# Cross-pair products of the final batch block: a third layout, with GpSimd adding up the products

### What does this kernel compute?

```python
# e: (2048, 32, 64), 32 embeddings gathered for each example; W: (496, 64, 64), one matrix per pair of fields
idx_i, idx_j = np.triu_indices(32, k=1)
left = jnp.einsum('bpd,pde->bpe', e[:, idx_i], W)
z = jnp.sum(left * e[:, idx_j], axis=-1)                 # (2048, 496)
h = jnp.concatenate([z, dense_ctx], axis=1)              # (2048, 512)
h = jnp.maximum(h @ W_top1 + b_top1, 0.0)                # 512 -> 512
h = jnp.maximum(h @ W_top2 + b_top2, 0.0)                # 512 -> 256
y = h @ W_top3                                           # 256 -> 1
```

### What does the change do?

In the final block the 32 near steps of x pairs 4 to 11 with 12 to 15, and their 16 rounds, are replaced by 32 *mirror* steps. A mirror step takes one x pair m of 4 to 11 and one group of 128 examples, which stand on partitions: TensorE multiplies them with the matrices of (m, 12) to (m, 15), VectorE multiplies the 1024 columns with the rows of x pairs 12 to 15 as gathered, and GpSimd folds the products of two steps in halves (64 columns to 32, 16, ... 1), in six levels, seven instructions in all, into `cz`. The buffers are `raw` and the part of `x` that holds pairs 0 to 3. A new transpose of `cz`, `second`, three steps before the block's end, and a copy by ScalarE make the second chunk of `z`. The gathers of pairs 12 to 15 go to the `kept` buffer of the block before. In the first 17 cross steps of the final block VectorE sums 8 of the 16 segments rather than 4. The order of near steps, of transposes and of weight columns changes in all blocks, since pairs 12 to 15 among themselves now come last, and in the final three blocks a transpose is taken in early only when its rows landed 7 us before in the model.

```diff
-ACT_SEGS = [12, 12, 12, 12, 12]
+ACT_SEGS = 12
+EARLY_SEGS = 8
+LAST = BLOCKS - 1
+HELD = PAIRS - KEPT
+MIRRORS = [(m, s) for m in range(KEPT, HELD) for s in range(SUBS[LAST])]
...
+NEAR_OF = [[p for p in range(len(NEAR)) if t < LAST or not MIRRORED <= p < LATE] for t in range(BLOCKS)]
+STEPS = [NEARS[t] + CROSSES[t] + (len(MIRRORS) if t == LAST else 0) for t in range(BLOCKS)]
...
+MSLOTS = 4
+MIRROR_FROM = 32
+EARLY = 17
...
+def act_segs(t, k):
+    return EARLY_SEGS if t == LAST and k < EARLY else ACT_SEGS
...
-            due = far * (NEARS - 7) < (near - 7) * CROSSES[t]
+            if t < LAST:
+                due, can_mirror = far * (NEARS[t] - 7) < (near - 7) * CROSSES[t], False
+            else:
+                due = far * (MIRROR_FROM - 7) < (i - 7) * EARLY if i < MIRROR_FROM else \
+                    (far - EARLY) * (STEPS[t] - MIRROR_FROM - 8) < (i - MIRROR_FROM) * (CROSSES[t] - EARLY)
+                can_mirror = mirror < len(MIRRORS) and len(turned) > t * PAIRS + HELD and \
+                    len(landed) == BLOCKS * PAIRS and pe > landed[-1] + 1 and \
+                    mirror * (STEPS[t] - 8 - MIRROR_FROM) < (i - MIRROR_FROM) * len(MIRRORS)
...
+            folds = 0
+            for k in range(0, len(MIRRORS), 2):
+                m, s = MIRRORS[k]
+                pool.wait_ge(prods_ready, MIRROR_DONE[k + 1])
+                v = mprods_of_two(k).rearrange("p (e n) -> p e n", n=D)
+                n = D // 2
+                while n > 1:
+                    nc.gpsimd.tensor_tensor(v[:, :, 0:n], v[:, :, 0:n], v[:, :, n:2 * n], ALU.add).then_inc(folded, 1)
+                    folds += 1
+                    pool.wait_ge(folded, folds)
+                    n //= 2
+                for a in range(2):
...
+                    last = nc.gpsimd.tensor_tensor(to[:, :, q, :, c:c + 2], half[:, :, :, :, 0], half[:, :, :, :, 1],
+                                                   ALU.add)
+                last.then_inc(mirror_summed, 1)
...
+            def mirror(t, k):                                   # TensorE
+                (m, s), u = MIRRORS[k], MIRROR_DONE[k] - 1
+                c = CHUNK_COL[HELD - 1]
+                pe.wait_ge(x_ready, t * PAIRS + m + 1)
+                pe.wait_ge(prods_ready, u - RING + 1)
+                cols = slice(m * BANK + s * P, m * BANK + (s + 1) * P)
+                weights = w[:, c:c + 4 * HELD_STEP].rearrange("p (k n) -> p k n", k=4)
+                c = NEAR_COL[MIRRORED + m - KEPT] - c
+                for a, half in ((0, low), (1, high)):
+                    last = nc.tensor.matmul(left_bank(u, a, BANK).rearrange("p (k n) -> p k n", k=4), x[half, cols],
+                                            weights[half, :, c:c + P], start=True, stop=True)
+                last.then_inc(left_ready, 1)
...
+            def second():
+                side_free()
+                pe.wait_ge(mirror_summed, len(MIRRORS) // 2)
+                for v in range(SUBS[LAST]):
+                    last = nc.tensor.transpose(side[:, v * P:(v + 1) * P],
+                                               cz[:, 2 * BANK + v * P:2 * BANK + (v + 1) * P], ident[:, :])
+                last.then_inc(second_turned, 1)
...
+            def mirror(t, k):                                   # VectorE
+                (m, s), u = MIRRORS[k], MIRROR_DONE[k] - 1
...
+                if k >= MSLOTS:
+                    dve.wait_ge(mirror_summed, (k - MSLOTS) // 2 + 1)
+                dve.wait_ge(left_ready, u + 1)
+                nc.vector.tensor_tensor(mprods(k).rearrange("p (a n) -> p a n", a=2), left_both(u, BANK),
+                                        held_rows(s).rearrange("p (a n) -> p a n", a=1).to_broadcast([P, 2, BANK]),
+                                        ALU.mult).then_inc(prods_ready, 1)
```

More of the change, by code:

```diff
@@ L32 @@
 SEGS = 2 * 2 * KEPT
-ACT_SEGS = [12, 12, 12, 12, 12]
+ACT_SEGS = 12
+EARLY_SEGS = 8
 CROSSES = [(PAIRS - KEPT) * s for s in SUBS]
-NEAR, GROUP = [], []
+LAST = BLOCKS - 1
+HELD = PAIRS - KEPT
+MIRRORS = [(m, s) for m in range(KEPT, HELD) for s in range(SUBS[LAST])]
+NEAR, GROUP, late = [], [], []
 for n in range(1, PAIRS):
-    more = [(m, n) for m in (range(n) if n < KEPT else range(KEPT, n))]
-    if n == PAIRS - 1 or n % 4 == 1 and n > 1:
-        more.append((None, 3 if n == PAIRS - 1 else n // 4 - 1))
+    more = [(m, n) for m in (range(n) if n < KEPT else range(KEPT, min(n, HELD)))]
+    if n == HELD - 1:
+        more, late = more[:3], more[3:]
+    if n > HELD:
+        late += [(m, n) for m in range(HELD, n)]
+    if n == HELD + 1:
+        late.append((None, 2))
+    if n % 4 == 1 and 1 < n < HELD:
+        more.append((None, n // 4 - 1))
     NEAR += more
     GROUP += [n] * len(more)
-NEARS = len(NEAR)
-OWN_AT = [NEAR.index((None, g)) for g in range(4)]
-STEPS = [NEARS + c for c in CROSSES]
+LATE = len(NEAR)
+NEAR += late + [(None, 3)]
+GROUP += [PAIRS - 1] * (len(NEAR) - LATE)
+MIRRORED = LATE - 32
+assert all(NEAR[MIRRORED + 8 * k + m - KEPT] == (m, HELD + k) for k in range(4) for m in range(KEPT, HELD))
+NEAR_OF = [[p for p in range(len(NEAR)) if t < LAST or not MIRRORED <= p < LATE] for t in range(BLOCKS)]
+NEARS = [len(steps) for steps in NEAR_OF]
+OWN_AT = [[steps.index(NEAR.index((None, g))) for g in range(4)] for steps in NEAR_OF]
+STEPS = [NEARS[t] + CROSSES[t] + (len(MIRRORS) if t == LAST else 0) for t in range(BLOCKS)]
 START = [sum(STEPS[:t]) for t in range(BLOCKS + 1)]
+NSTART = [sum(NEARS[:t]) for t in range(BLOCKS + 1)]
 CSTART = [sum(CROSSES[:t]) for t in range(BLOCKS + 1)]
@@ L58 @@
         col += KEPT_COLS
-    for p in range(NEARS):
+    for p in range(LATE):
         if GROUP[p] == n:
@@ L63 @@
 CHUNK_COL.append(col)
+for p in range(LATE, len(NEAR)):
+    NEAR_COL.append(col)
+    col += P
+CHUNK_COL.append(col)
+HELD_STEP = CHUNK_COL[HELD] - CHUNK_COL[HELD - 1]
+assert all(NEAR_COL[p + 8] - NEAR_COL[p] == HELD_STEP for p in range(MIRRORED, LATE - 8))
 RING = 3
@@ L68, with row_of @@
 RAWS = 4
-ROUNDS = NEARS // 2
+MSLOTS = 4
+MIRROR_FROM = 32
+EARLY = 17
 BURST = 4
-BURSTS = NEARS // BURST
-CHUNK_ROUNDS = [16, 16, 6]
-SUMMED = len(CHUNK_ROUNDS)
+ROUNDS = [n // 2 for n in NEARS]
+RSTART = [sum(ROUNDS[:t]) for t in range(BLOCKS + 1)]
+BURSTS = [n // BURST for n in NEARS]
+SUMMED = 3
 CHUNKS = SUMMED + 1
-CHUNK_END = [sum(CHUNK_ROUNDS[:c + 1]) for c in range(SUMMED)]
+def row_of(p):
+    return p // 2 // 16, p // 2 % 16
+CHUNK_END = [[sum(row_of(steps[2 * r])[0] <= c for r in range(ROUNDS[t])) for c in range(SUMMED)]
+             for t, steps in enumerate(NEAR_OF)]
+SUMMED_DONE = [[t * SUMMED + c + 1 - (t == LAST and c > 0) for c in range(SUMMED)] for t in range(BLOCKS)]
 DENSE = 16
 DENSE_ROW = P - DENSE
-CROSS_ROWS = [r for r in range(DENSE_ROW) if r % 32 >= 2 * CHUNK_ROUNDS[-1]]
+CROSS_ROWS = [r for r in range(DENSE_ROW) if r % 32 >= 2 * (row_of(len(NEAR) - 1)[1] + 1)]
 Z_ORDER = [0, 1, 3, 2]
@@ L92 @@
 FIRST_LAYER = [TOPS[t] + H1 // P * PARTS[t] for t in range(BLOCKS)]
-def chunk_of(r):
-    c = next(c for c in range(SUMMED) if r < CHUNK_END[c])
-    return c, r - (CHUNK_END[c] - CHUNK_ROUNDS[c])
+def act_segs(t, k):
+    return EARLY_SEGS if t == LAST and k < EARLY else ACT_SEGS
 def schedule():
-    order, turns, pieces, cross, sums, waiting = [], {}, {}, {}, {}, 0
+    order, turns, pieces, cross, sums, waiting, reduce = [], {}, {}, {}, {}, 0, 0
     pool, pe, dve, act = 4.0, 0.0, 0.0, 0.0
-    turned, landed, left_done, acc_done, to_sum = [], [], [], [], []
+    turned, landed, left_done, acc_done, to_sum, folded = [], [], [], [], [], []
+    crossed_at = [0] * BLOCKS
     def land(g):
@@ L112, in land @@
         t, n = divmod(g, PAIRS)
-        if n >= KEPT:
+        if t == LAST and n == HELD:
+            pool = max(pool, crossed_at[t - 1])
+        elif n >= KEPT and (t < LAST or n < HELD):
             r = t * (PAIRS - KEPT) + n - KEPT - RAWS
@@ L141, in schedule @@
         order.append(here)
-        near, far, todo = 0, 0, list(PIECES[t - 1]) if t else []
+        near, far, mirror, todo = 0, 0, 0, list(PIECES[t - 1]) if t else []
         crossed = t == 0
-        spread = (BURSTS - 1) / len(todo) if len(todo) > H1 // P + MLPS else 0
+        spread = (BURSTS[t] - 1) / len(todo) if len(todo) > H1 // P + MLPS else 0
         last, since = {}, -9
-        reduce = (64 * (SEGS - ACT_SEGS[t]) + 150) / 960
+        last_near = {}
+        for j, p in enumerate(NEAR_OF[t]):
+            for n in range(4 * NEAR[p][1], 4 * NEAR[p][1] + 4) if NEAR[p][0] is None else NEAR[p]:
+                last_near[n] = j
         def make(where):
@@ L157, in may_turn @@
                 return False
+            ahead = 1 if t < 2 else 7
             if g // PAIRS == t:
-                return pe > landed[g] + 1
+                return pe > landed[g] + ahead
             n = g % PAIRS
-            free = near > OWN_AT[0] if n < KEPT else near == NEARS or near > NEAR.index((n, PAIRS - 1)) \
-                if n < PAIRS - 1 else False
```

(87 more changed lines are left out.)

131 lines of the change are left out of this document (89 added, 42 removed).

### What does the profiler show before the change?

The page is one execution under the profiler, slowest core; times in us unless marked ns, Lnnn a source line. Parts: engine busy times, 40 slices in busy tenths (PEclk is TensorE's granted clock), DMA queues, the critical chain, the costliest instruction groups (busy, mean ns, idle before and its releaser), DMA issues.

```text
span 809.3 us, 16402 instructions
## 1 busy us (share of the span) xinstructions
PE 771.9 (95%) x4592; PEld 323.7 (40%) x4592; DVE 643.4 (79%) x765; ACT 621.7 (77%) x4756; POOL 483.5 (60%) x516
## 2 busy tenths in 40 slices
PE   2888879999999999999999999999999999999998
PEld 1455434434434333333334443343333443434333
DVE  1577577899987778999987878889978878898960
ACT  1556395898948769999867969789885869889782
POOL 6777777777777777777777777777377740000000
PEclk9999999999999999999999999999999999999999
DMA  4761211112122121111122121112022110001000
GB/s 132 232 228 34 47 47 28 47 28 48 27 55 53 27 53 28 29 41 41 28 53 54 28 53 27 28 35 49 10 54 53 27 43 2 1 2 29 0 2 1
DMA packets 27292, 36.46 MB, mean 45 GB/s; under 512 B 10592, under 2 KB 13840, under 8 KB 27072
## 3 DMA queue, kind: packets, MB, share of 16 engines
q0 software_dynamic: 16384, 16.81, 9.2%
q1 hardware_dynamic: 10528, 18.50, 7.7%
q10 hardware_dynamic: 288, 0.10, 0.1%
HBM read 26.97 MB, written 0.01 MB: 33 GB/s over the span
## 4 chain that ended last, share of the span: by engine, by line
PE 86%; DVE 6%; ACT 4%; issue 2%; POOL 1%; DMA 1%; DVEq 0%; POOLq 0%; ACTq 0%
PE left L519 29%; PE left L533 20%; PE z_sum L550 17%; PE side L574 6%; PE side L497 4%; ACT cprods L675 4%; DVE cprods L772 3%; PE side L578 3%; PE left L510 2%; PE left L574 2%; DVE prods L763 2%; PE left L578 1%; PE left L520 1%; POOL kept L462 1%; DMA raw<-in_tbl,idx 1%
## 5 line engine op out<-in xcount | busy, mean ns | idle before, releaser
L675 ACT ACTIVATE cprods<-cprods 128x64 f32<-128x64 f32 x2304 | 551.7, 245 | 30.2 <-DVE cprods L772 30.1
L462 POOL DMA_INDIRECT raw<-in_tbl,idx x384 | 362.4, 944 | 132.5 <-issue 114.7
L675 ACT ACTIVATION_READ_ACCUMULATOR cprods<-cprods 128x1 f32 x2304 | 440.3, 191 | 0.0
L763 DVE TENSOR_TENSOR prods<-left,x 128x1024 f32<-128x1024 f32 (+2 forms) x360 | 351.9, 1004 | 79.1 <-PE left L520 70.6
L519 PE MATMUL left<-x,w 64*128 64x512 f32 (+2 forms) x720 | 307.8, 529 | 7.5 <-DVE cprods L772 6.6
L520 PE MATMUL left<-x,w 64*128 64x512 f32 (+2 forms) x720 | 308.1, 530 | 0.0
L772 DVE TENSOR_TENSOR cprods<-left,kept 128x1024 f32<-128x1024 f32 x192 | 233.6, 1218 | 55.2 <-PE left L534 50.7
L533 PE MATMUL left<-w,x 64*128 64x512 f32 x384 | 205.8, 619 | 5.9 <-DVE cprods L772 4.1
L534 PE MATMUL left<-w,x 64*128 64x512 f32 x384 | 206.4, 620 | 0.0
L519 PEld LDWEIGHTS left<-x,w 64*128 64x128 f32 x720 | 118.6, 189 | 162.8 <-issue 88.6
L550 PE MATMUL z_sum<-prods,sel 128*32 128x512 f32 (+2 forms) x1520 | 150.8, 515 | 0.0
(11 more groups left out here) (36 smaller groups left out, 250.0 us busy)
## 6 DMA issues: line engine op xcount, KB each, us to landing
raw<-in_tbl,idx POOLq DMA_INDIRECT x384
mixed<-x SPq DMA_DIRECT2D x48, 128.0 KB
kept<-in_tbl,idx POOLq DMA_INDIRECT x128, 2.4
w<-in_w_pairs SPq DMA_DIRECT2D x2, 896.0 KB
mixed<-x SPq DMA_DIRECT2D x16, 96.0 KB
w<-in_w_pairs SPq DMA_DIRECT2D x2, 640.0 KB, 3.8
w<-in_w_pairs SPq DMA_DIRECT2D x1, 1024.0 KB, 7.1
w<-in_w_top SPq DMA_DIRECT2D x1, 1024.0 KB
```

The lines of the kernel that those rows point to most:

```text
L462: pool.indirect_dma_start(rows, None, tables[2 * n + h], bass.IndirectOffsetOnAxis(ap=idx[:, i:i + 1], axis=0),).then_inc(landed, 16)
L675: last = nc.scalar.activation(one, one, ACT.Copy, accum_out=cz[:, c:c + 1])
L763: nc.vector.tensor_tensor(prods_both(q, wide), left_both(u, wide), by, ALU.mult).then_inc(prods_ready, 1)
```

### How long did it take before?

| | before |
|---|---|
| time, median of 3 | 811.43 us |
| profiled execution: its time, its span | 811.13 us, 809.3 us |
| TensorE (PE) busy | 771.9 us, 95% |
| VectorE (DVE) busy | 643.4 us, 79% |
| ScalarE (ACT) busy | 621.7 us, 77% |
| GpSimd (POOL) busy | 483.5 us, 60% |
| share of the chain that ended last: PE, DVE, ACT | 86%, 6%, 4% |
| VectorE multiply of 1024 columns, mean of one | 1217 to 1218 ns |
| ScalarE sum of one segment of 64 (ACTIVATE part), mean of one | 245 ns |

### Faster or slower?

New time over old: 0.9955, so close to no change.

The changed kernel takes 807.43 us (median of 5 runs, 806.64 to 808.49) where the kernel before takes 811.13 us in the same comparison (5 runs): 3.7 us less, ratio 0.9955, 95% interval 0.9942 to 0.9968. The profiled execution has a span of 806.2 us against 809.3 us. The range held the time, near its upper end; the gain is 3.7 us where 8.9 us was forecast.

The account below looks back on a forecast made before the run. TensorE was taken to bound the final block, VectorE next: demands of 168 and 163 us, not gapless, gave a block of 173 us, 9 us less than before. Predicted 802.5 us, range 797 to 809.

Parts of the forecast that it names:

- What TensorE is spared: Final block: 16 rounds less, 14.8 us; new transpose returns about half a microsecond; TensorE's demand falls from 182 to some 168 us.
- VectorE's and ScalarE's load: Final block: four more segments in 17 cross steps bring VectorE to 162.7 us; ScalarE loses 68 segments, 16.7 us.
- at that share the block takes 178 us, at 97% it takes 168. I take 173 us: Final block's length from VectorE's busy share, 91% at its best stretch before; 173 us is 9 us less than before.
- the feared loss: Final block: folds of 9.1 us make VectorE, then TensorE wait; time about 828 us; slower in all: 0.11.
- Tail and other blocks: The tail after the final block's steps and the other blocks were to stay within a microsecond or so.

### Why was the prediction right in direction and wrong in size?

**The main cause of the measured outcome.** The change spares TensorE 14.8 us of rounds in the final block, and 12.3 us of it come back, because TensorE's steps stretch while it waits for VectorE to empty a pair of banks. VectorE was already close behind. In the kernel before, with nothing changed but 13 us of TensorE's late rounds taken out, the time fell by only 4.0 us, about as much as by the whole change (3.7 us); with some 16 us of VectorE's late multiplies taken out too, it fell by 12.6 us, and with those alone by 1.0 us, which is not distinguishable from nothing. In the changed kernel, with half of each mirror multiply left out, the steps shrank by 6.5 us and the time by 6.6 us. GpSimd held up neither engine. Of the growth, 5.9 us lie in the first 32 steps, which the change packs with 17 cross steps, of 8 sums on VectorE each. There TensorE stands idle while VectorE is busy throughout (1.13 and 1.09 of 2 us against 2.00, from 618 to 622 us). This part of the block takes 52.7 us rather than 48.8, so a share of the loss comes with how the change loads these steps; what a looser order would bring was not tried.

**What TensorE is spared: right.** The forecast took 16 rounds at 1.85 us for two, 14.8 us. Measured on TensorE's sequence in the final block, the rounds went from 35.2 to 20.4 us. The new transpose of four tiles took 0.59 us, as estimated. A mirror step does cost TensorE what a near step did: where nothing holds it up, its two halves follow at 0.43 us as well.

**VectorE's and ScalarE's load: right.** 162.7 us were forecast for VectorE; it is busy 162.6 us from the block's first to its last multiply (157.9 before). ScalarE fell from 150.9 to 137.7 us in the same count. That VectorE takes 8 rather than 4 of the 16 segments of the 17 early cross steps is a need while these steps stand so close together: with the old split put back in the changed kernel the time rose by 9.2 us to 816.6 us, with 11.4 us of waits of VectorE for ScalarE.

**The step that failed: "at that share the block takes 178 us, at 97% it takes 168. I take 173 us".** "That share" is 91%, read from one stretch before the change; the step is the term for how much of the block VectorE can fill once TensorE is relieved. 173 us mean a share of 94% over the whole block; measured, the steps take 178.8 us (181.5 before) and VectorE is busy for 91% of them. The pessimistic end of the forecast's own pair, 178 us, was the right one. The 91% was read from the last stretch, 31.06 of 34 us, which runs on behind the last multiply at 782.35 us; up to there it is 30.08 of 32.35 us, 93%:

```profile
750.00:782.35 32.35, 32.34 (x190) 12.10 (x190) 30.08 (x33) 28.46 (x234) 0.00 (x0) 1.00 0.00 1
```

So towards the block's end little room was left even before the change. The changed kernel reaches 87, 91, 95 and 92% in the four parts of the block: 94% is possible for some 40 us, but not over the whole block. VectorE idles for about a microsecond behind a piece of MLP work on TensorE, and TensorE idles for about one where three sums of VectorE, or a few multiplies at 1.13 us against TensorE's 0.86 us a step, fill the three pairs of banks; neither gives its idle time back. Two engines at an estimated 168 and 163 us of work took 179 us together, where the forecast let them take 173. That the 91% of a wrongly bounded stretch comes out as the average of the block is a coincidence.

**Not one engine's fault.** In the changed kernel, 17 us less for VectorE brought 6.6 us, and 9.4 us less for TensorE brought 5.8 us. Each is the limit a part of the time. That a deeper ring of banks would recover the rest is argued, not shown: it wasn't tried.

**GpSimd: the feared loss did not come.** The forecast needed GpSimd to fold the products of two mirror steps within 7.2 us and feared 9.1 us; a fold takes 5.9 us, and VectorE never waited for it. Its first level, 1024 sums for each partition, is recorded with 2.36 us, where a VectorE multiply of 1024 columns, which reads one input from PSUM, is recorded with 1.22 us: 1.9 times as much. The Trainium skill's GPSIMD Engine Reference, section 3.1, puts a GpSimd add of two fp32 inputs at 1.96 times VectorE's time, 4497 ns for 2048 columns; the trace agrees, for half of those columns.

**Nothing lost by sharing.** The mirror multiplies, which run while GpSimd folds, took 1212 to 1226 ns, and the cross multiplies took 1218 ns on average both before and after. The Trainium skill's SBUF — State Buffer, section "SBUF: two separate sides", says that the two engines block each other only when VectorE runs in a two-port mode or reads two inputs from SBUF; one input of these multiplies comes from PSUM, and the trace agrees.

**Tail and other blocks: right.** What follows the last step takes 27.4 us in both, and the block's first multiply starts at 599.6 us against 600.8 us, within the scatter of that start (up to 601.5 us in another profiled execution of the changed kernel's order).

### What carries over to other kernels?

Before pricing what a change takes off the busiest engine, ask how far behind the next engine is in the same stretch. In the late half of the old block VectorE was busy for 89% and then 94% of the time beside TensorE, and 13 us of TensorE's work taken out there were worth 4 us, but 12.6 us once VectorE had been relieved too. Read the follower's share stretch by stretch, end each stretch where the follower's work ends, and do not carry the share of one good stretch over a whole block: here VectorE filled 87% of the first part and 95% of the third. Look also at what the change adds to the follower and where: VectorE's extra sums all fall in the first 50 us, and that part became longer. A cheap test of such a change is to leave the work out of the old kernel before building its replacement: here it would have shown 4.0 us.

### What did the runs show of the hardware?

The fold of halves on GpSimd costs 2.36 us for 1024 sums, 1.28 us for 512, 0.74 us for 256, 0.46 us for 128 and 0.30 us for 64 a partition. These lie within 0.03 us of a line of about 2.15 ns for each sum (2.36 less 0.30 us over 960) and 0.16 us for the instruction, so even the strided levels of 64 sums are cheap. The five levels of one buffer in the trace of the changed kernel, by shape (busy us and mean ns of one, then idle time before them):

```profile
L591 POOL TENSOR_TENSOR x<-x 128x1024 f32<-128x1024 f32 x8 | 18.9, 2359 | 6.8 <-DVE x L970 6.8
...
L591 POOL TENSOR_TENSOR x<-x 128x512 f32<-128x512 f32 x8 | 10.2, 1278 | 0.6
L591 POOL TENSOR_TENSOR x<-x 128x256 f32<-128x256 f32 x8 | 5.9, 739 | 0.6
...
L591 POOL TENSOR_TENSOR x<-x 128x128 f32<-128x128 f32 x8 | 3.7, 459 | 0.6
...
L591 POOL TENSOR_TENSOR x<-x 128x64 f32<-128x64 f32 x8 | 2.4, 297 | 0.6
```
